# Expert up projection with stationary weights and an untransposed hidden tile

### What is the reference?

```python
def _L1_ffn_ref(x, router_w, w1, w2):
    ...
    logits = jnp.einsum('nc,ec->ne', xf, router_w)
    probs = jax.nn.softmax(logits, axis=-1)
    top_w, top_i = jax.lax.top_k(probs, TOP_K)
    top_w = top_w / jnp.sum(top_w, axis=-1, keepdims=True)
    comb = jnp.einsum('nk,nke->ne', top_w, jax.nn.one_hot(top_i, E, dtype=xf.dtype))
    h = jax.nn.gelu(jnp.einsum('nc,ech->enh', xf, w1), approximate=False)
    y = jnp.einsum('enh,ehc->enc', h, w2)
    out = jnp.einsum('ne,enc->nc', comb, y)
...
x = x + _L1_ffn_ref(_layernorm(x, axis=-1), L1_ffn_router_w, L1_ffn_w1, L1_ffn_w2)
```

### What was edited?

The four 128x128 pieces of a tile's up weights become the stationary operand and the transposed tokens the moving one, so the hidden tile leaves TensorE with the hidden index on the partitions. The Gelu writes it where the down projection reads it; `turn_hidden` and VectorE's copy of the hidden tile out of PSUM are gone. VectorE instead reads the tile's expert into a register and copies that expert's up weights (128x512 float32, SBUF to SBUF) into one of two fixed buffers, from which TensorE reads. The loop on TensorE has one iteration less, with the up projection of tile i+1 ahead of the down projection of tile i.

```diff
--- before.py
+++ after.py
@@ -157,7 +157,7 @@
         def tiles_at(at, n, shape):
             return arena[:, at:at + n * shape].rearrange("p (u k) -> p u k", u=n)
 
-        eh = tiles_at(0, 2, HC1 * P)
+        w1_now = tiles_at(0, 2, HC1 * P)
         ehT = tiles_at(2 * HC1 * P, 2, HC1 * P)
         ex = tiles_at(4 * HC1 * P, NX, D)
         exT = tiles_at(4 * HC1 * P + NX * D, 2, D)
@@ -229,9 +229,8 @@
         exT_ready = sem("exT_ready")
         exT_copied = sem("exT_copied")
         eh_up = sem("eh_up")
+        w1_taken = sem("w1_taken")
         eh_ready = sem("eh_ready")
-        ehT_ready = sem("ehT_ready")
-        ehT_copied = sem("ehT_copied")
         ey_down = sem("ey_down")
         ey_ready = sem("ey_ready")
         Y_loaded = [sem(f"Y{g}_loaded") for g in range(NG)]
@@ -313,7 +312,7 @@
         NS = 2 * NT
         QUERY, KEY = 0, 1
         rank_b, rows_b = bank[6], bank[4]
-        ext_b, eup_b, eht_b, ey_b = bank[0:2], bank[2:4], bank[4:6], bank[6:8]
+        ext_b, eup_b, ey_b = bank[0:2], bank[2:4], bank[6:8]
 
 
         @block.sync
@@ -640,8 +639,8 @@
                     copy_exT(i + 1)
                 act.wait_ge(eh_up, i + 1)
                 if i >= 2:
-                    act.wait_ge(ehT_ready, i - 1)
-                nc.scalar.activation(eh[:, i % 2], eup_b[i % 2][:, :], ACT.Gelu).then_inc(eh_ready, 1)
+                    act.wait_ge(ey_down, i - 1)
+                nc.scalar.activation(ehT[:, i % 2], eup_b[i % 2][:, :], ACT.Gelu).then_inc(eh_ready, 1)
             for g in range(NG):
                 act.wait_ge(Y_loaded[g], 16 * TOP)
                 for t in range(g * GT, (g + 1) * GT):
@@ -986,18 +985,24 @@
             settle()
             nc.vector.nop().then_inc(index_ready, 1)
 
-            for i in range(ET + 1):
-                if i < ET:
-                    dve.wait_ge(ehT_ready, i + 1)
-                    if i >= 2:
-                        dve.wait_ge(ey_down, i - 1)
-                    nc.vector.tensor_copy(ehT[:, i % 2], eht_b[i % 2][:, :]).then_inc(ehT_copied, 1)
-                if i >= 1:
-                    j = i - 1
-                    dve.wait_ge(ey_down, j + 1)
-                    if j >= 4:
-                        dve.wait_ge(ey_stored[j % 4], 16 * (j // 4))
-                    nc.vector.tensor_copy(ey[:, j % 4], ey_b[j % 2][:, 0:D]).then_inc(ey_ready, 1)
+            def take_weights(i):
+                expert = dve.value_load(expert_i[0:1, i:i + 1], min_val=0, max_val=NE - 1)
+                if i >= 2:
+                    dve.wait_ge(eh_up, i - 1)
+                nc.vector.tensor_copy(w1_now[:, i % 2], w1_s[:, expert, :, :].rearrange("p k h -> p (k h)")).then_inc(
+                    w1_taken, 1)
+
+            dve.wait_ge(ld["w1"], 16)
+            dve.wait_ge(expert_ready, 1)
+            take_weights(0)
+            take_weights(1)
+            for j in range(ET):
+                if j >= 1 and j + 1 < ET:
+                    take_weights(j + 1)
+                dve.wait_ge(ey_down, j + 1)
+                if j >= 4:
+                    dve.wait_ge(ey_stored[j % 4], 16 * (j // 4))
+                nc.vector.tensor_copy(ey[:, j % 4], ey_b[j % 2][:, 0:D]).then_inc(ey_ready, 1)
 
             for g in range(NG):
                 dve.wait_ge(Y_loaded[g], 16 * TOP)
@@ -1285,20 +1290,15 @@
 
             def go_up(i):
                 pe.wait_ge(exT_copied, i + 1)
+                pe.wait_ge(w1_taken, i + 1)
                 if i >= 2:
                     pe.wait_ge(eh_ready, i - 1)
-                mm(eup_b[i % 2][:, :], exT[:, i % 2], w1_s[:, expert[i], :, :].rearrange("p k h -> p (k h)")).then_inc(eh_up, 1)
-
-            def turn_hidden(i):
+                for k in range(HC1):
+                    last = mm(eup_b[i % 2][:, k * P:(k + 1) * P], w1_now[:, i % 2, k * P:(k + 1) * P], exT[:, i % 2])
+                last.then_inc(eh_up, 1)
+
+            def go_down_expert(i):
                 pe.wait_ge(eh_ready, i + 1)
-                if i >= 2:
-                    pe.wait_ge(ehT_copied, i - 1)
-                for k in range(HC1):
-                    last = nc.tensor.transpose(eht_b[i % 2][:, k * P:(k + 1) * P], eh[:, i % 2, k * P:(k + 1) * P], id_s[:, :])
-                last.then_inc(ehT_ready, 1)
-
-            def go_down_expert(i):
-                pe.wait_ge(ehT_copied, i + 1)
                 if i >= 2:
                     pe.wait_ge(ey_ready, i - 1)
                 for k in range(HC1):
@@ -1311,17 +1311,15 @@
             pe.wait_ge(expert_ready, 1)
             expert = {}
             turn_in(0)
-            for i in range(-1, ET + 1):
+            for i in range(-1, ET):
                 if i + 1 < ET:
                     expert[i + 1] = pe.value_load(expert_i[0:1, i + 1:i + 2], min_val=0, max_val=NE - 1)
                 if 0 <= i + 2 < ET:
                     turn_in(i + 2)
                 if i + 1 < ET:
                     go_up(i + 1)
-                if 0 <= i < ET:
-                    turn_hidden(i)
-                if i >= 1:
-                    go_down_expert(i - 1)
+                if i >= 0:
+                    go_down_expert(i)
 
 
 def _spectral_tables(np):
```

### Where does the old version spend its time?

One profiled execution on the slowest core, in us unless ns is written; L12 is line 12 of the kernel. 1 busy time (PEld: TensorE's weight loads), 2 busy tenths in 40 slices (PEclk: granted clock), 3 DMA queues, 4 the chain that ended last, 5 costly groups with the idle time before them and its releaser, 6 DMA issues.

```text
span 504.5 us, 7774 instructions
## 1 busy us (share of the span) xinstructions
PE 388.9 (77%) x2601; PEld 263.4 (52%) x2601; DVE 279.3 (55%) x785; ACT 166.9 (33%) x337; POOL 149.8 (30%) x151
## 2 busy tenths in 40 slices
PE   2998508943899999677999999989127999999910
PEld 2555304532667777443556556558114777676700
DVE  3484893997664666944544544565881444333423
ACT  1332102340333333275454454442003333333312
POOL 1101491264100000308000000012026777777633
PEclk9999856976699999895555555565556999999965
DMA  7700000020690000046251500002001111111253
GB/s 235 256 2 0 0 0 0 2 62 1 227 272 23 1 1 1 1 95 149 49 88 23 105 2 0 1 2 84 0 0 44 47 50 50 47 50 45 47 143 110
DMA packets 19051, 29.19 MB, mean 58 GB/s; under 512 B 4218, under 2 KB 14569, under 8 KB 17860
## 3 DMA queue, kind: packets, MB, share of 16 engines
q1 hardware_dynamic: 16516, 24.02, 17.8%
q0 software_dynamic: 2496, 4.66, 3.5%
HBM read 21.33 MB, written 7.80 MB: 58 GB/s over the span
## 4 chain that ended last, share of the span: by engine, by line
PE 51%; DVE 9%; DMA 6%; issue 3%; POOL 3%; SPq 1%; ACT 1%; POOLq 0%; DVEq 0%; ACTq 0%
PE bank L1012 37%; PE bank L1208 7%; DMA arena<-normed,from_i 3%; PE bank L1297 3%; PE bank L1226 2%; POOL expert_out L491 2%; DMA stack<-arena 2%; DVE xn L687 1%; DMA shared<-expert_out 1%; PE bank L1082 1%; PE bank L1284 1%; DVE shared L972 1%; DVE stats L670 1%; POOL arena L477 1%; DVE X L831 1%
## 5 line engine op out<-in xcount | busy, mean ns | idle before, releaser
L1012 PE MATMUL bank<-w_s,arena 128*128 x390 | 82.5, 347 | 0.0
L447 POOL TENSOR_SCALAR veps<-mv 128x4 f32<-128x4 f32 x16 | 3.7, 228 | 263.9 <-DVE mv L673 263.8
L994 DVE COPY arena<-bank 128x512 f32<-128x512 f32 x39 | 27.0, 691 | 57.2 <-PE bank L1297 57.0
L503 ACT ACTIVATE arena<-bank 128x128 f32<-128x128 f32 (+1 forms) x71 | 23.1, 352 | 98.8 <-PE bank L1284 62.3
L831 DVE SCALAR_TENSOR_TENSOR X<-bank,comb,X 128x128 f32<-128x128 f32 x144 | 40.5, 344 | 23.8 <-PE bank L1012 23.8
L1012 PEld LDWEIGHTS bank<-w_s,arena 128*128 128x128 f32 x390 | 50.1, 193 | 1.5 <-issue 0.6
L1012 PEld LDWEIGHTS bank<-down_s,arena 128*128 128x128 f32 x288 | 37.7, 191 | 18.5 <-issue 16.3
L503 ACT ACTIVATE Ct<-bank 128x128 f32<-128x128 f32 (+1 forms) x80 | 32.2, 405 | 39.3 <-PE bank L1208 30.0
L491 POOL DMA_INDIRECT expert_out<-arena,to_i x39 | 39.3, 1007 | 16.1 <-issue 8.9
L477 POOL DMA_INDIRECT arena<-normed,from_i x39 | 38.0, 975 | 19.8 <-issue 10.4
L1012 PE MATMUL bank<-W,spec 128*128 128x128 f32 (+1 forms) x128 | 39.6, 454 | 1.8 <-ACT arena L503 1.8
(11 more groups left out here) (175 smaller groups left out, 649.5 us busy)
## 6 DMA issues: line engine op xcount, KB each, us to landing
w_s<-in_w SPq DMA_DIRECT2D x2, 2048.0 KB, 11.2
shared<-expert_out SPq DMA_DIRECT2D x8, 256.0 KB, 4.9
stack<-w_s SPq DMA_DIRECT2D x8, 192.0 KB, 2.8
shared<-stack SPq DMA_DIRECT2D x8, 192.0 KB
stack<-arena SPq DMA_DIRECT2D x8, 192.0 KB, 4.8
arena<-stack SPq DMA_DIRECT2D x8, 192.0 KB
X<-in_x_t SPq DMA_DIRECT2D x4, 256.0 KB, 7.5
Ct<-in_c_t SPq DMA_DIRECT2D x4, 256.0 KB, 7.4
```

What stands on the lines that cost most here:

```text
L503: return nc.scalar.activation(dst, src, ACT.Copy)
L994: nc.vector.tensor_copy(ehT[:, i % 2], eht_b[i % 2][:, :]).then_inc(ehT_copied, 1)
L1012: return nc.tensor.matmul(dst, lhsT, rhs, start=start, stop=stop, **kw)
```

### What were the times without the change?

| what | value |
|---|---|
| time, median of 3 runs | 505.3 us (503.95 to 506.5) |
| span of the profiled execution | 504.5 us |
| PE (TensorE matmul) busy | 388.9 us, 77% |
| DVE (VectorE) busy | 279.3 us, 55% |
| ACT (ScalarE) busy | 166.9 us, 33% |
| POOL (GpSimd) busy | 149.8 us, 30% |
| loop over the 39 tiles | from the first fetch at 378.17 us to the last scatter issued at 482.15 us |
| granted TensorE clock in that loop | 1.00 of full speed from 390 us on |

### Faster or slower?

The edit cost 6.5% of the run time.

The changed kernel takes 537.9 us (median of 4 runs, 536.47 to 538.91) against 505.15 us for the kernel before in the same runs: 1.065 times as long, 95% interval 1.0623 to 1.0675, or 32.7 us more.

What follows compares the result with a forecast made beforehand. GpSimd bound the kernel before; the change closes a VectorE-TensorE ring. 38 turns of 3.1 us take 118 us instead of 91.3 us: 26 us more, less 1.4 us at the start, about 530 us; 515 to 553 us, 8 times in 10.

Steps and rivals of the forecast that it cites:

- What bounds the loop: Expert loop before: GpSimd's scatter and fetch, each behind a 0.30 us gap, set the pace at 2.59 us per tile.
- The ring: VectorE and TensorE queues: down projection, result copy, weight copy, signal, up projection follow in turn, 3.0 to 3.3 us per tile.
- four of the links: Per tile: 1.09 us to result copy, 0.29 us result copy, 0.4 to 0.7 us weight copy, about 0.9 us up projection.
- The mis-sized term: VectorE's register load and the signal to TensorE, per tile: an estimated 0.3 us more.
- the start: Before the loop's first scatter, which waited 2.65 us: it could come some 1.4 us earlier.
- The weight copy waiting for GpSimd: VectorE's weight copy might wait for GpSimd's 1 us instructions, making a turn up to 4 us; no separate chance given.
- The other side: Weight copy and register load cost little, GpSimd's 2.59 us sets the pace: about 502 us; faster by over 0.5%: 6%.

### Why was the prediction right, and which term it sized wrong?

The main cause of the 32.7 us is a ring that the change closes: VectorE's copy of the weights for tile i+1 stands in its queue behind the result copy of tile i-1, which waits for that tile's down projection; and TensorE cannot start the down projection of tile i before the up projection of tile i+1, which needs that copy. One turn is one tile, and takes 3.34 us where the loop took 2.4 us per tile on average. With the copy moved one tile ahead in VectorE's queue, and no operation added or removed, the kernel took 503.2 us and not 537.9 us.

- What bounds the loop. The prediction said that GpSimd's issues, 2.59 us per tile, set the pace before, so that dropping the transposes and the copy out of PSUM could bring little. This held: with the ring opened in this way, the changed arithmetic gave 0.4% (ratio 0.9959, interval 0.994 to 0.9979), and 91.2 us passed from the first to the last scatter, against 91.3 us before.
- The ring. The prediction named its links and put the time on the slower side. This held, and so did four of the links nearly as priced: 1.09 us forecast from the down projection to the result copy and 1.10 us measured, 0.29 us and 0.29 us for that copy, 0.4 to 0.7 us and 0.43 us for the weight copy, about 0.9 us and 0.97 us for the up projection.
- The mis-sized term. Register load and signal together were estimated at 0.3 us; measured were 0.46 us between the two copies and 0.10 us up to the matmul, 0.56 us in all. The load itself, 0.30 us, ran beside the result copy; in the 0.46 us stood the register operations behind it (0.19 and 0.06 us) and an assertion (0.02 us). With the expert not read at run time (load and register operations left out, each tile's copy from an expert that the program fixes) the kernel took 519.7 us, 18.1 us less, so this link alone is worth over half of the loss. The load and the operations were not left out one by one. The prediction reckoned with 38 turns of 3.1 us, 118 us from the first to the last scatter; the trace shows 125.6 us: 37 steps of 3.36 us on average, most of them 3.34 us, and a last one of 1.29 us. These 8 us, less 0.7 us as the start came 2.1 us earlier and not 1.4 us, are most of the distance from the forecast 530 us to the measured 537.9 us.
- The weight copy waiting for GpSimd, up to 4 us a turn, was held possible. In the changed kernel it did not happen. The listing of the weight copies of the changed kernel by tile (durations in ns: min/median/max):

```profile
L992 DVE COPY arena<-w_s x39: 426/427/443, 377.5 to 508.1; 128x512 f32 x39
```

Of 39 copies none took over 0.443 us, the median 0.427 us, so none of them was held up. This is the timing of this ring: a copy ran from 390.43 to 390.86 us, all but the end of it in a pause of GpSimd, and the scatter that started at 390.77 us took its usual 1.00 us. With the expert not read at run time, 15 of the 39 copies started 0.58 to 0.60 us into a fetch and took 0.61 to 0.63 us. The Trainium skill, SBUF — State Buffer, section "SBUF: two separate sides", says that GpSimd cannot write DMA descriptors while VectorE runs a float32 copy from SBUF to SBUF in a mode that takes both ports. The traces agree with that: with the copies added to the kernel before, whose pace GpSimd sets, a scatter that started 0.06 us behind a copy (458.81 after 458.75) took 1.25 us and not 1.01 us. Few issues met a copy so, and the whole kernel took only 0.8 to 2.8 us more.
- The other side. About 502 us was named as the time if the ring stayed below GpSimd's 2.59 us. The opened ring took 503.2 us, so that price was sound; the condition was not met.

### What carries over to other kernels?

When work moves to an engine that already serves the end of a tile, write down the queue order of both engines and look for a ring that passes through each of them once per tile: its links add up, however idle the engines are. A copy that fills one of two buffers belongs as early in its queue as the buffer is free, ahead of the wait for a later result; here this one line was worth 35 us. Reading an index at run time counts as a link of such a ring, and it is more than the load: the load of 0.30 us ran beside the copy ahead, yet 0.46 us stood between the two copies, and leaving the load and its register operations out gave back 18.1 us.

### What did the runs show of the hardware beyond that?

- A float32 copy of 128x512 from SBUF to SBUF took 0.43 us on VectorE, the copy of the same size out of PSUM 0.69 us.
- VectorE and GpSimd blocked each other only in part of GpSimd's 1 us issue. With the weight copy one tile ahead in VectorE's queue, copies that started 0.55 us and 0.68 us into an issue (441.79 after 441.24, 439.32 after 438.64) took 0.70 and 0.58 us, and with the copies added to the kernel before one that started 0.73 us in (441.16 after 440.43) took 0.54 us: all three end as if they had started about 0.83 us into the issue and run for 0.43 us. A copy that started 0.16 us into a fetch (445.31 after 445.15, with the copy one tile ahead) took 0.43 us, and the fetch its usual 0.98 us. The Trainium skill, SBUF — State Buffer, section "Who interferes with whom", says that whoever comes first holds the shared ports for its whole instruction and the other fully blocks. For these indirect DMA issues the traces differ: a copy runs inside an issue at its full speed if it starts early enough in it. What GpSimd does in that later part was not tried.
- A scatter that waited starts about 0.8 us after the result copy ends: 390.77 us after 389.97 us in the changed kernel, and 390.82 us after 389.99 us for the first one of the kernel before. This start lies outside the ring, as there are four result buffers, so it cost nothing per turn.
- The granted TensorE clock stayed at 1.00, the upper of its two levels, from 390 to 480 us in the changed kernel, although PE was busy for 57.2 of these 90 us and for 87.1 of them before.
